# Four chained cross-attention blocks: the order of TensorE's groups inside a slot, in the stages with 64-wide heads

## The edit

Before a slot's other jobs, TensorE now does the BD job of the slot and then the value products, both behind the scores. The slots of the eight BD jobs are a fixed list, and the deadlines of their Q and E jobs follow from it. The work that is left is spread with a budget that counts only jobs that can be placed before the last slot.

```diff
+BD_SLOTS = [10, 12, 13, 14, 16, 18, 20, 21]
...
             if self.bias == "seg":
-                todo["E", t] = (read + 1, need - 6)
-                todo["BD", t] = (read + 2, H + 2 * t - 4)
+                todo["Q", t] = (read, BD_SLOTS[t] - 2)
+                todo["E", t] = (read + 1, BD_SLOTS[t] - 1)
+                todo["BD", t] = (BD_SLOTS[t], BD_SLOTS[t])
         start, end = FROM + 2, H + FROM - 1
         for slot in range(start, end + 1):
-            budget = sum(cost[k] for k, _ in todo) / (end + 1 - slot)
+            budget = sum(cost[k] for k, t in todo if todo[k, t][0] < end) / max(end - slot, 1)
             spent = 0
+            for job in [j for j in todo if j[0] == "BD" and BD_SLOTS[j[1]] == slot]:
+                assert job[1] == 0 or ("E", job[1]) in when
+                spent += cost["BD"]
+                del todo[job]
+                put(job, slot)
...
                     if kind == "BD":
-                        return when.get(("E", t), slot) < slot
+                        return False
...
                         if s and i % 2 == 0:
                             scores(s, b, i)
+                        for job in jobs[:2]:
+                            if job[2][0] == "BD":
+                                project(*job)
+                        jobs = [j for j in jobs if j[2][0] != "BD"]
+                        if due_v := behind(s, b, before, i, LAG_V):
+                            pv(*due_v, s is not None)
                         for job in jobs[:1]:
                             project(*job)
                         if due_t := behind(s, b, before, i, LAG_T):
                             turned(*due_t)
                         for job in jobs[1:2]:
                             project(*job)
-                        if due_v := behind(s, b, before, i, LAG_V):
-                            pv(*due_v, s is not None)
                         if due_o := behind(s, b, before, i, LAG_V + 1):
                             out(*due_o)
```

## What the kernel has to compute

```python
# block 0: sa, then ca (context = ctx)
q, k, v = heads(ln(x) @ wq), heads(ln(ctx) @ wk), heads(ln(ctx) @ wv)
attn = softmax((q @ k.T + rel_pos_bias) * SCALE)
x = x + merge(attn @ v) @ wo + bo
...
# block 2: xl
ac = einsum('bqnd,bcnd->bnqc', q + content_bias, k)
bd = _rel_shift(einsum('bqnd,brnd->bnqr', q + position_bias, r), k.shape[1])
ef = einsum('bqnd,snd->bnqs', q + segment_bias, segment_encoding)   # picked by segment_matrix
probs = softmax((ac + bd + ef) / sqrt(64) - NEG * content_mask)
attn_out = einsum('bqnd,hnd->bqh', einsum('bnqc,bcnd->bqnd', probs, v), Wo)
```

## Baseline

| what | value |
|---|---|
| time, median of 3 | 1900.75 us |
| profiled execution: its time, its span | 1908.75 us, 1906.2 us |
| TensorE matmuls busy | 1640.4 us, 86% of the span |
| VectorE, ScalarE, GpSimd busy | 54%, 47%, 34% |
| mean of VectorE's copy of turned probabilities (`probs_out`, line 1178) | 423 ns |
| value products of the 64-wide stages (line 1915) | 1792 matmuls, mean 272 ns |
| TensorE busy in 200 to 300 us, 400 to 500 us, 1200 to 1300 us | 92.86, 96.38, 92.01 us |

### Profiler output for the unedited kernel

The page is one execution under the profiler, slowest core; times in us unless marked ns, Lnnn a source line. Parts: engine busy times, 40 slices in busy tenths (PEclk is TensorE's granted clock), DMA queues, the critical chain, the costliest instruction groups (busy, mean ns, idle before and its releaser), DMA issues.

```text
span 1906.2 us, 44656 instructions
## 1 busy us (share of the span) xinstructions
PE 1640.4 (86%) x12684; PEld 1223.0 (64%) x12684; DVE 1023.2 (54%) x3558; ACT 894.7 (47%) x2785; POOL 652.4 (34%) x940
## 2 busy tenths in 40 slices
PE   3999999999999894778888888999999996868886
PEld 2677777777777583555656556676666664746664
DVE  1444455555555413776666445555555654457775
ACT  1444444444444321435666454555555562236664
POOL 0222222222222202554444244445454552024443
PEclk8999989999999996879999999999999998989997
DMA  7910003000000201000000143334333431000000
GB/s 179 187 34 0 0 9 125 9 8 8 8 8 0 92 17 58 1 9 15 21 21 17 53 126 100 94 104 120 103 103 92 132 104 48 0 18 19 18 12 20
DMA packets 72656, 99.78 MB, mean 52 GB/s; under 512 B 10265, under 2 KB 69503, under 8 KB 72063
## 3 DMA queue, kind: packets, MB, share of 16 engines
q1 hardware_dynamic: 72574, 98.78, 19.0%
HBM read 63.20 MB, written 35.56 MB: 52 GB/s over the span
## 4 chain that ended last, share of the span: by engine, by line
PE 30%; issue 10%; DVE 6%; DMA 5%; ACT 5%; POOL 3%; SPq 1%; DVEq 1%; ACTq 0%; POOLq 0%
PE ps_job L1661 8%; PE ps_four L1661 7%; DMA skew_xl<-bd_stage 3%; PE ps_out L1814 2%; DMA ctx_in<-in_ctx 2%; PE ps_turned L1896 2%; ACT v L1006 2%; PE ps_turned L1915 2%; PE ps_four L1778 2%; PE ps_four L1888 2%; PE ps_out L1661 1%; PE ps_turned L1794 1%; PE ps_out L1929 1%; ACT w L940 1%; POOL bd_stage L818 1%
## 5 line engine op out<-in xcount | busy, mean ns | idle before, releaser
L853 POOL TENSOR_SCALAR probs<-probs,rr 112x375 f32<-112x375 f32 (+1 forms) x384 | 201.6, 525 | 646.9 <-DVE rr L1492 646.9
L1105 ACT ACTIVATE probs<-biased,mx 112x375 f32<-112x375 f32 (+1 forms) x384 | 205.6, 535 | 401.2 <-DVE mx L1487 381.7
L1178 DVE COPY probs_T<-ps_turned 125x336 f32<-125x336 f32 (+1 forms) x384 | 162.3, 423 | 143.8 <-PE ps_turned L1896 141.2
L885 POOL TENSOR_SCALAR v<-v,rr 112x375 f32<-112x375 f32 x256 | 148.6, 599 | 233.2 <-DVE rr L1350 233.2
L1487 DVE CUSTOM_DVE_ANT_0 biased<-ps_four,w 112x375 f32<-112x375 f32 x256 | 138.6, 541 | 145.0 <-PE ps_four L1888 143.3
L818 POOL TENSOR_TENSOR bd_stage<-bd_stage,content_mask 112x486 f32<-112x486 f32 x128 | 168.3, 1333 | 101.1 <-DVE bd_stage L1281 101.1
L1006 ACT ACTIVATE v<-w,mx 112x375 f32<-112x375 f32 x256 | 154.0, 606 | 99.9 <-DVE mx L1339 99.5
L1896 PE MATMUL ps_turned<-ident,probs 112*125 112x112 f32 (+1 forms) x896 | 173.1, 287 | 19.6 <-ACT att_T L940 18.5
L1896 PEld LDWEIGHTS ps_turned<-ident,probs 112*125 112x125 f32 (+1 forms) x896 | 124.0, 182 | 62.7 <-issue 27.4
L1888 PE MATMUL ps_four<-kT,qz 64*112 64x375 f32 (+1 forms) x768 | 145.8, 457 | 12.9 <-DVE mx L1487 12.9
L1915 PE MATMUL ps_turned<-probs_T,v 125*64 125x112 f32 (+1 forms) x1792 | 130.0, 272 | 0.0
(11 more groups left out here) (235 smaller groups left out, 3819.2 us busy)
## 6 DMA issues: line engine op xcount, KB each, us to landing
skew_xl<-bd_stage SPq DMA_DIRECT2D x128, 212.6 KB, 2.8
w<-skew_xl SPq DMA_DIRECT2D x128, 164.1 KB, 2.7
ctx_in<-in_ctx SPq DMA_DIRECT2D x32, 375.0 KB
skew_ca<-ff_out SPq DMA_DIRECT2D x1, 3402.0 KB, 37.4
w<-skew_ca SPq DMA_DIRECT2D x1, 2625.0 KB, 25.1
region_b<-in_L_xattn_sa_wkv SPq DMA_DIRECT2D x1, 2048.0 KB, 9.9
region_a<-in_L_xattn_ca_wkv SPq DMA_DIRECT2D x1, 2048.0 KB, 29.1
region_b<-in_L_xattn_ff_w SPq DMA_DIRECT2D x2, 1024.0 KB, 6.2
```

What stands on the lines that cost most here:

```text
L853: nc.gpsimd.tensor_scalar(pb[0:S, k, 0:s.NK], pb[0:S, k, 0:s.NK], rr[0:S, k:k + 1], 1.0, ALU.mult, ALU.mult).then_inc(sems["normed"], 1)
L885: nc.gpsimd.tensor_scalar(pb8[0:S, k, :], pb8[0:S, k, :], rr8[0:S, k:k + 1], 1.0, ALU.mult, ALU.mult).then_inc(sems["normed"], 1)
L1105: nc.scalar.activation(pb[0:S, k, 0:s.NK], tb[0:S, i % 2, 0:s.NK], ACT.Exp, bias=mx[0:S, k:k + 1], scale=-1.0, accum_out=rs[0:S, k:k + 1]) ...
L1178: return nc.vector.tensor_copy(out, in_)
```

## Measured

Run time went up by 1.2%.

The kernel after took 1927.34 us (median of 4 runs, 1920.94 to 1929.25), the kernel before 1900.83 us on the same chip: ratio 1.0119, 95% interval 1.0077 to 1.0161. It is slower, and the forecast was 1882 us. The profiled execution after has a span of 1925.3 us, 19.1 us more than before.

What follows compares the result with a forecast made beforehand. TensorE's instruction sequence was taken to set the pace in the three stages with 64-wide heads. Savings of 7.6 and 17.3 us, less about 6 us for late copies, left 19 us: 1882 us, between 1865 and 1900 us.

Steps and rivals of the forecast that it cites:

- few waits on ScalarE: Projections in the three stages with 64-wide heads: spread almost as before, their few waits on ScalarE left unchanged.
- TensorE busy 92 of 100 us: Position stage: matmuls busy 92 us in a 100 us stretch, so only shortening TensorE's own sequence counts.
- slower way: Value products wait for VectorE's copy, bunched pairs hold up banks: 0.2 us in 192 slots, +38 us, 1939 us; chance 0.10.
- the last pair's slot as 20: Position stage, kernel before: pairs read from the trace in slots 10, 11, 12, 13, 15, 17, 18 and 20.
- 24.9 for eight: Three stages, eight batches: position pairs behind scores save 7.6 us, value products 17.3 us, together 24.9 us.
- The price of a border: TensorE, between products using parts of the array and work using all of it: 0.09 us per border.
- The term for the value products: 192 value products in three stages go from two borders of their own to one: 0.09 us each, 17.3 us.
- The late copy: Self attention: VectorE's copy of turned probabilities some 0.2 us late in 32 slots, taking back about 6 us.

## Looking back

### Why the prediction was wrong

**The main cause.** The change makes TensorE wait for ScalarE to empty the banks of the position products, and its clock falls behind such waits. In six batches of the position stage these waits went from 7.8 to 19.3 us, TensorE's idle time from 25.2 to 37.0 us and its granted clock from 1.00 to 0.95, and the stage took 388.9 instead of 367.9 us: 21.0 us more, where the whole span grew by 19.1 us; the other stages nearly cancel each other. It is the early place of the position pairs, with the jobs that move up behind them, that does it: with only the value products moved, the six batches took 371.3 us and the kernel 1905.57 us against 1905.31; with the pairs pulled forward as well, on the old schedule, 391.1 us and 1927.97 us, a ratio of 1.0110.

**What failed.** The forecast put the projections' "few waits on ScalarE" into its sum as unchanged, and had no term for the clock. It saw TensorE busy 92 of 100 us and took its instruction stream for the only thing that counts. But a pair holds two of three banks; ScalarE empties them behind the slot's exponential and behind the store of the head four earlier. The early place, or a Q job numbered behind the pair, brings TensorE to these banks before they are free. The forecast did name bunched pairs that hold up the banks, as part of its slower way, but gave being slower by over 0.5% a chance of only 0.10. The timeline of before already held gaps that ended with this eviction:

```profile
1355.50 0.66 PE L1661 MATMUL ps_four<-region_a,qp 64*112 64x486 f32 x1 [0.44 <-ACT bd_stage L940]
1358.41 0.44 PE L1661 MATMUL ps_four<-ctx_T_halves,region_b_halves 128*128 128x376 f32 x1 [0.47 <-ACT bd_stage L940]
```

The forecast also read the last pair's slot as 20, where the schedule has it in 21, which changes no term.

**What the order saved and what took it back.** The saving was real. If TensorE does half as much in the time at half speed, its busy time less half of that time is its work at full clock, an estimate. All numbers are us, for six batches, after against before:

| stage | work at full clock | idle time | lost at half speed | length |
|---|---|---|---|---|
| self attention | 145.7 to 139.8 | 12.3 to 13.5 | 17.0 to 12.9 | 175.0 to 166.2 |
| cross attention | 274.0 to 264.2 | 10.9 to 11.0 | 0.0 to 10.2 | 284.9 to 285.5 |
| position stage | 341.0 to 331.4 | 25.2 to 37.0 | 1.7 to 20.5 | 367.9 to 388.9 |

By this estimate the new order saved 25 us of TensorE's work in six batches of the three stages, where the forecast had 19 (24.9 for eight). Waiting and half speed took back more: in the position stage 11.8 and 18.8 us.

**Borders.** The price of a border, 0.09 us, held: a pair behind scores takes 0.91 us after as before. The term for the value products, 0.09 us each, was too small in self attention: the period of two slots fell from 3.01 to 2.83 us, 0.18 us for each group. By the estimated work it was about 0.2 us in cross attention and, with the value products moved alone, 0.09 us in the position stage (341.0 to 336.7 us for 48 groups). The scores themselves gain nothing: directly in front of value products they take as long as in front of a transpose (0.39 us). The gain is in the transpose and the job behind it, which now stand next to each other. Self attention gained 8.8 us in six batches; its clock also rose, from 0.90 to 0.92, and by the table some 4 us of the gain are that.

**The late copy.** The forecast set 6 us aside for value products that wait for VectorE's copy in self attention. In six batches there is one such wait, of 0.3 us. It came in the position stage, once in each batch: 6 waits, 6.3 us.

**Cross attention.** Here 48 x 0.09 = 4.3 us were forecast for six batches, and it took 285.5 instead of 284.9 us. The gain was lost to half speed. TensorE now arrives earlier at the wait ahead of the context transposes: 1.80 us in one piece, before 1.21 us, and the clock was half for some 3.4 us behind it, so that the mean fell from 1.00 to 0.96. With the value products of slot 6 alone put back behind the X transposes, the wait was 1.21 us again, the clock 1.00 and six batches 277.9 us. So 7.0 us against before were there to be had.

**Half speed.** In the position stage of the kernel after, half speed took more (up to 18.8 us more than before) than the added idle time (11.8 us). The Trainium skill, page "TensorE: Matmul & The Clock Gate", section "A second HAM failure mode: psum-queue depth-cycling", tells of small idle gaps from rotating banks that make the clock oscillate; the trace agrees (0.58 and 1.14 us of idle for banks, then 3.4 us at a granted clock of 0.53). But the loss does not need it. With the new schedule and the value products left in their old place the stage took 391.1 us with only 6.8 us at half speed, and TensorE idled 45.6 us instead. How much of the 21 us would remain at full clock with the change as it is was not measured.

**What stays open.** Why an early pair costs 19.8 us in all its detail. A shorter round of the staging buffers (GpSimd's mask addition on 16 of 486 columns) won 9.4 us after and 8.0 us before, so it is not the difference. Transposes ahead of the pair changed 1.9 us, but that edit also gave up the borders between scores and pairs. What is left, and only argued, is ScalarE's own order: the eviction behind the slot's exponential, which itself waits for the scores made just ahead of the pair. The jobs behind the pair, which move up with it and need its banks, were not tried apart from it.

### What to carry to other kernels

Before a producer is moved forward on the busiest engine, count the buffers it fills and read who empties them, behind what: savings of 0.1 to 0.2 us a group are soon gone where one wait for a bank takes up to 1.2 us. Parts of a reordering are not additive; here each half was tried alone, and the half that looked harmless (a new list of jobs) was worst without the other. Where a stage's time does not fall though its sequence got shorter, look at the largest single gap and at the clock behind it: the value products moved back in one slot of sixteen gave cross attention 7.6 us.

### What the runs showed of the hardware

- In the kernel after, an idle piece of 1.80 us in cross attention was followed in each of six batches by a stretch at half speed, one of them at 0.52 of the clock, in which the scores took 1.53 us to the next start (436.82 to 438.35) instead of 0.82; with 1.21 us idle, six batches ran at 1.00. The gap alone does not decide it: with the value products forward alone, the first of six batches had the same 1.80 us of idle time and stayed at 1.00.
- Stages that no edit touched, between cross attention and the position stage, took 301.9 us at a clock of 0.96, 308.9 us at 0.93 and 312.5 us at 0.91 in different kernels. No edit is needed for this: the first of these kernels and the one with the value products forward alone (312.8 us at 0.91) order TensorE's work alike up to the position stage. So between two executions, here on two chips, the time of one and the same code moved by some 10 us with the clock, more than many changes are worth; a stage's own window should be compared ahead of the whole time.
